# Cross-attention in another order: the exchange product between two query products, the sine product after masking, the context copy later

## The edit

In TensorE's list the exchange product moves from behind both query products to between them, in the six steps, and the scores wait for the low part of the rotated query after their first three matmuls, not ahead of them. In VectorE's list the sine product moves from behind the low part of the transposed probabilities to right behind masking, and in the turn the low part of the rotated query moves from ahead of that of the transposed probabilities to behind that of the query. In ScalarE's list the context copy of the next batch moves behind the copy of the transposed probabilities, and in the turn the copies of the rotated query move to behind the query copy. No instruction is added or removed.

```diff
--- before.py
+++ after.py
@@ -1030,9 +1030,9 @@
                         exps(unit, b)
                         query(pair, j + 1)
                         rope(unit, pair, j + 1)
+                        probs_t(unit, b)
                         if a == CONTEXT_AT:
                             context(nxt)
-                        probs_t(unit, b)
                         exps(unit, a + 2)
                     norm_t(nxt, 0)
                     mixed(pair, HP - 2)
@@ -1049,10 +1049,10 @@
                     mixed(pair, HP - 1)
                     plain_rope(pair, HP + 1)
                     exps(unit, H)
-                    rope(unit, pair, HP + 1)
                     probs_t(unit, H)
                     exps(unit, H + 1)
                     query(pair, HP + 1)
+                    rope(unit, pair, HP + 1)
                     latent_rows(nxt)
                     probs_t(unit, H + 1)
                     exps(unit, H + 2)
@@ -1186,8 +1186,8 @@
                         a, b = 2 * j, 2 * j + 1
                         mixed(pair, j - 1)
                         masked(unit, b)
+                        rotated(pair, j + 1)
                         probs_t(unit, a)
-                        rotated(pair, j + 1)
                         normalize(unit, b)
                         query(pair, j + 1)
                         rope(unit, a + 2)
@@ -1220,10 +1220,10 @@
                     rotated(pair, HP + 1)
                     normalize(unit, H)
                     masked(unit, H + 1)
-                    rope(unit, H + 2)
                     probs_t(unit, H)
                     normalize(unit, H + 1)
                     query(pair, HP + 1)
+                    rope(unit, H + 2)
                     probs_t(unit, H + 1)
                     masked(unit, H + 2)
                     v.wait_ge(res_in, now.done(16, 16))
@@ -1372,11 +1372,12 @@
                     n = h % 2
                     pe.wait_ge(s_masked, unit.done(h - 1))
                     pe.wait_ge(qa_lo, pair.done(h // 2))
-                    pe.wait_ge(qr_lo, unit.done(h))
                     for t in range(ST):
                         rows = slice(t * P, (t + 1) * P)
                         bank = s_ps[:, t * S:(t + 1) * S]
                         product(pe, bank, [w[:, n, rows] for w in q], [w[:] for w in kt], True, False)
+                        if t == 0:
+                            pe.wait_ge(qr_lo, unit.done(h))
                         pe.matmul(bank, qr[n][:, rows], kr[0][:], start=False, stop=False)
                         last = pe.matmul(bank, qr[n][:, rows], kr[1][:], start=False, stop=True)
                     last.then_inc(s_mm, 1)
@@ -1442,8 +1443,8 @@
                         scores(unit, pair, b)
                         probs_t(unit, a)
                         query(pair, j + 1, 0)
+                        swapped(pair, j + 1)
                         query(pair, j + 1, 1)
-                        swapped(pair, j + 1)
                         if j == 1:
                             pe.wait_ge(out_ready, now.done(1, SEED))
                         projected(pair, a - 2, both)
```

## The program it belongs to

```python
kv_c = kv @ W_kvc
q_c = q @ W_dq
q_nope = (q_c @ W_uq).reshape(b, lq, H, HD).transpose(0, 2, 1, 3)
q_rope = _rope((q_c @ W_qr).reshape(b, lq, H, R).transpose(0, 2, 1, 3), lq)
k_nope = (kv_c @ W_uk).reshape(b, lk, H, HD)
v = (kv_c @ W_uv).reshape(b, lk, H, HD)
k_rope = _rope(kv_c @ W_kr, lk)
scores = (jnp.einsum('bhqd,bkhd->bhqk', q_nope, k_nope) + jnp.einsum('bhqr,bkr->bhqk', q_rope, k_rope)) * scale
good = (k_ids <= qs) & (k_ids >= qs - LOOKBACK)
attn = jax.nn.softmax(jnp.where(good[:, None, :, :], scores, NEG), axis=-1)
out = jnp.einsum('bhqk,bkhd->bqhd', attn, v).reshape(b, lq, H * HD)
return out @ W_o
```

## The kernel as it stood

| | before |
|---|---|
| median of 3 runs | 3246.49 us |
| profiled execution: its time, its span | 3246.34 us, 3244.5 us |
| mean granted TensorE clock | 0.963 |
| TensorE busy | 3020.1 us, 93% |
| VectorE busy | 2177.2 us, 67% |
| ScalarE busy | 1615.7 us, 50% |
| GpSimd busy | 713.2 us, 22% |
| DMA, mean over the span | 46 GB/s |

### One profiled run, no edit

The page is one execution under the profiler, slowest core; times in us unless marked ns, Lnnn a source line. Parts: engine busy times, 40 slices in busy tenths (PEclk is TensorE's granted clock), DMA queues, the critical chain, the costliest instruction groups (busy, mean ns, idle before and its releaser), DMA issues. The chain is left out here.

```text
span 3244.5 us, 60256 instructions
## 1 busy us (share of the span) xinstructions
PE 3020.1 (93%) x19878; PEld 2708.2 (83%) x19878; DVE 2177.2 (67%) x6588; ACT 1615.7 (50%) x4336; POOL 713.2 (22%) x738
## 2 busy tenths in 40 slices
PE   5999999999999994899999999999999996869798
PEld 5889889898889883888888888888888886858697
DVE  5666666666666664677777777777777776684333
ACT  4444444444444443555555555555555553423354
POOL 1000000000000000333333333333333331006266
PEclk8999999999999997999999999999999997589899
DMA  3000000000000004000000000000000004303366
GB/s 133 20 19 19 19 19 19 26 32 19 19 19 19 19 19 152 21 26 26 26 26 26 26 26 26 13 26 26 26 18 21 26 26 149 112 32 120 130 166 152
DMA packets 87523, 149.71 MB, mean 46 GB/s; under 512 B 10511, under 2 KB 24463, under 8 KB 86977
## 3 DMA queue, kind: packets, MB, share of 16 engines
q1 hardware_dynamic: 77328, 132.38, 11.6%
q0 software_dynamic: 10160, 16.93, 2.4%
HBM read 97.88 MB, written 60.70 MB: 49 GB/s over the span
## 5 line engine op out<-in xcount | busy, mean ns | idle before, releaser
L989 ACT ACTIVATE b_pr<-b_pr,b_top 128x256 f32<-128x256 f32 x518 | 259.6, 502 | 237.9 <-DVE b_top L1129 237.5
L544 POOL TENSOR_TENSOR a_res<-a_res,a_bp 128x512 f32<-128x512 f32 x32 | 40.9, 1280 | 1112.5 <-DVE a_pr L449 1112.5
L1272 POOL TENSOR_TENSOR b_qp_lo<-b_qplain,b_qp_hi 128x256 fp32r<-128x256 f32 x130 | 95.6, 736 | 759.8 <-ACT b_qplain L971 759.8
L340 ACT ACTIVATE a_pr<-a_pr,a_top 128x128 f32<-128x128 f32 x259 | 104.2, 402 | 282.0 <-DVE a_top L439 282.0
L1129 DVE CUSTOM_DVE_ANT_0 b_pr<-b_s_ps,b_mask 128x256 f32<-128x256 f32 x518 | 198.6, 420 | 46.9 <-PE b_s_ps L1381 39.6
L1144 DVE TENSOR_TENSOR b_pt_lo<-b_t_ps,b_pt_hi 128x512 fp32r<-128x512 f32 x258 | 178.3, 691 | 54.2 <-ACT b_pt_hi L995 39.9
L995 ACT ACTIVATE b_pt_hi<-b_t_ps 128x512 fp32r<-128x512 f32 x258 | 154.0, 597 | 116.3 <-PE b_t_ps L1391 113.9
L103 PE MATMUL b_o_ps<-b_wvo_hi,b_z_hi 128*128 128x512 f32 x512 | 210.3, 411 | 0.0
L103 PE MATMUL a_o_ps<-a_wp_hi,a_y_hi 128*128 128x512 f32 x512 | 204.3, 399 | 0.0
L105 PE MATMUL a_o_ps<-a_wp_hi,a_y_lo 128*128 128x512 f32 x512 | 202.8, 396 | 0.0
L104 PE MATMUL a_o_ps<-a_wp_lo,a_y_hi 128*128 128x512 f32 x512 | 202.1, 395 | 0.0
(11 more groups left out here) (374 smaller groups left out, 11032.6 us busy)
## 6 DMA issues: line engine op xcount, KB each, us to landing
e_xin<-xg SPq DMA_DIRECT2D x8, 1300.0 KB, 9.9
b_xin<-x SPq DMA_DIRECT2D x18, 512.0 KB, 3.9
b_ctr<-in_ctx_t SPq DMA_DIRECT2D x18, 512.0 KB, 4.7
xg<-s_zeros SPq DMA_DIRECT2D x7, 1300.0 KB, 16.2
a_xin<-in_x SPq DMA_DIRECT2D x17, 512.0 KB, 3.3
a_res<-in_x SPq DMA_DIRECT2D x16, 512.0 KB, 4.0
x<-a_res SPq DMA_DIRECT2D x16, 512.0 KB, 2.7
b_res<-x SPq DMA_DIRECT2D x16, 512.0 KB, 3.6
```

Of the source, the lines that this page charges most:

```text
L989: last = act.activation(pr[n][:, t, :], pr[n][:, t, :], ACT.Exp, bias=top[n][:, t:t + 1], scale=-1.0, accum_out=rsum[n][:, t:t + 1])
```

## A guess before measuring

TensorE, 93% busy, was taken as the bound; context copy 0.8, turn 0.5 and usual step 0.3 us sum to 1.6 us per batch, 26 us over 16 batches: 3246.5 less 26 is 3220.5, predicted 3221 us, range 3210 to 3238.

## On the chip

The edit saved 1.3% of the run time.

The kernel with the change took 3202.65 us (median of 4 runs, 3198.51 to 3210.9) against 3246.3 us before (median of 4): 43.7 us less, ratio 0.9871 with a 95% interval of 0.9858 to 0.9885. The forecast was 3221 us, with a range from 3210 to 3238 us, so the way was right and the gain, 25 us, was sized too small.

A forecast was written before the change was run, and what follows sets the result against it.

The forecast's parts named there:

- TensorE is the bound and only waits can be won: Cross-attention: TensorE is 93% busy, its products without gaps but for short waits; the change can only win or lose such waits.
- The context copy: Once per batch, ScalarE's 1.06 us context copy precedes the transposed probabilities' copy; moving it behind gains about 0.8 us per batch.
- The turn: Between batches, moving ScalarE's rotation copies behind the query copy brings the exponentials forward some 0.7 us; gain 0.5 us per batch.
- the 0.2 us that were set aside: In the turn, left for a new wait because the moved rotation copies delay the next probability copy.
- the moved wait of the scores keeps the move free: In the turn, letting scores start ahead of the low rotated query keeps moving the rotation copies free; no separate size.
- The usual step: Exchange product 0.6 us earlier frees ScalarE and VectorE sooner, taking most of 28 waits of 0.2 us: 0.3 us per batch.
- The strongest way to the other side: In 96 steps, TensorE might wait 0.4 us for GpSimd's low part: 38 us, about 3258 us; chance of slower 0.05.

## Review

### Why the prediction was right in its way and too small in its size

The main cause of the 43.7 us is that the rotation of the queries comes earlier in the six steps of a batch (each step does one pair of heads), so that ScalarE's rotation copies, and in the fourth step the context copy behind them, no longer hold up the copy of the transposed probabilities, for which the mixing product waits. In the third step that copy began 0.93 us after the start of the transposition before, behind the rotation copies, and 0.64 us after it with the change, when ScalarE had been idle for 0.83 us. With only the exchange and the sine product moved, in these steps, the kernel took 3219.48 us, 27 us less than before (ratio 0.9915, 0.9892 to 0.9939). The turn, the stretch between the steps of two batches, is the second cause: with its moves alone the kernel took 3232.61 us, 13.9 us less. Moving the context copy on top of these brings nothing that the traces show: the batch is 1.81 us shorter with the exchange and sine product moved, 0.79 us with the turn's moves, and 2.57 us with everything. No kernel was run with these two moves and the context copy left in its place; that it brings nothing rests on the sum, 2.60 against 2.57 us.

**"TensorE is the bound and only waits can be won."** Right. The products, the clock (0.963 and 0.964) and the compute instructions of every engine are the same, and a batch went from 86.78 to 84.21 us by TensorE's waits alone.

**"The context copy: about 0.8 us per batch."** The wait was there, and moving the copy alone took 0.92 us per batch and 9.9 us off. But in this change the move was not needed: with the exchange and sine product moved, and the copy in its old place, the fourth step, where the context copy stands, was as short (9.68 us) as with both (9.70 us). The context copy only held up the probabilities because the rotation copies ahead of it were late. The sum counted the right stretch, and did not see that the earlier rotation removes the same wait by itself, so that the two gains do not add.

**"The turn: 0.5 us per batch."** Right mechanism, 0.79 us measured. The idle time of 0.96 us that the list showed ahead of the second transposition was 1.15 us by the starts (the projections ahead of it took 2.53 us from start to start, where six at 0.23 us take 1.38), and 0.88 us of it went. The last scores' stretch, which ends where the mixing product can start, grew by 0.18 us, about the 0.2 us that were set aside, but the transposition's own stretch fell by 0.09. That the moved wait of the scores keeps the move free is not tested by itself; ahead of the turn's first scores it brought nothing (0.72 and 1.33 us became 0.59 and 1.45).

**"The usual step: 0.3 us per batch."** This is the step that failed most: a term of 0.3 us that measured 0.85. Leaving out the fourth step, the stretches from the second transposition to the end of the mixing product became 1.5 us per batch shorter, and 0.6 us came back ahead of the first transposition (0.75 with the fourth); by whole steps, the five are 0.85 us shorter. With 0.91 us in the fourth step and 0.76 in the turn, where 0.8 and 0.5 were forecast, that is 2.5 of the 2.57 us. The forecast had added up the waits that the profile's list of TensorE's waits showed, 28 of 0.2 us in 1,200 us, which are 0.39 us per batch, and taken most of them. But a product of 128x256 is drawn 0.28 us long, and the next can start 0.12 us after it; the idle time is counted from the drawn end. So every such wait is listed 0.16 us short, as the fourth step's, 1.03 us by the starts and 0.87 in the list, and one under 0.16 us shows as nothing. The first three steps, in which the list had no wait at all, had scores of 1.27 to 1.47 us ahead of the mixing product against 1.18 after the change. The Trainium skill says in "Perfetto Trace Analysis", ahead of its first section, that matmul busy time is a bad metric for judging how close a kernel is to roofline, because matmuls are pipelined. The traces agree: the same 19878 products were busy 16 us less after the change, though nothing in them had changed.

**What the forecast did not have at all.** It counted 0.6 us for the earlier exchange product. The addition on GpSimd also became 0.51 us shorter, 0.74 us in place of 1.25, since VectorE's normalizing multiplication no longer starts just ahead of it: with the sine product ahead of the low part of the probabilities, that low part stands between them, and their collision is gone. The multiplication now starts 0.55 us after the addition, and takes 0.73 in place of 0.69 us. The sum of the rotated query was thus ready about 1.1 us earlier against the transposition of the same step (the addition ended 3.9 us after that transposition's start before, and 2.8 us after). With the exchange product moved alone the multiplication paid in the addition's place, 1.25 us, and the kernel gained 9.6 us; with the sine product moved alone the collision was gone too, but VectorE waited 0.96 us for the exchange product, normalization came late, and the kernel lost 8.4 us. How the 1.81 us divide between the order and the collision can't be said from these runs, as no kernel had both products early and the collision left.

**What was given back.** After the change the first transposition of a step waits for masking, exponentials and normalization of its head, 0.75 us per batch, which the mixing product's old wait for the low part of the probabilities had covered. With one projection of each step also moved behind the scores, to give that chain 0.69 us more, the wait was gone (the stretches that held it became 0.84 us shorter), but the batch fell by 0.34 us only, to 83.87 us: in the last two steps the scores then waited for the rotated query, 0.33 us more in each than in the others.

**"The strongest way to the other side: the exchange product waits for GpSimd."** It did not come. In the third step after the change GpSimd's low part ended at 2021.39 and the exchange product started at 2021.76, right behind the query product; the forecast had left 0.5 us of slack there, and 0.37 were left.

### What to carry to other kernels

Where one engine's instructions overlap in the drawing, size a wait from the distance between starts against the same distance where nothing waits, not from the idle time that is listed; here the list showed a quarter of what the usual steps held. Two edits that shorten the same chain do not add up, and two halves of one reordering may each be worth little or less than nothing alone: the sine product moved earlier in VectorE's list paid only when the exchange product that it waits for was moved earlier too, and cost 8.4 us without. Before counting on a shorter chain, look for the next chain that the old wait had covered.

### What the runs showed of the hardware

GpSimd's addition of two SBUF operands (128x256) takes 0.74 us beside a VectorE operation that reads PSUM and one SBUF operand, and 1.25 us when VectorE's multiplication of two SBUF operands began 0.04 us ahead of it: over all eight traces, from 1400 to 2600 us, every addition that began 0.02 to 0.05 us behind the multiplication took 1.24 to 1.27 us. With the exchange product moved alone the addition began 0.03 to 0.07 us ahead in 95 pairs of that stretch, took 0.74 us each time, and the multiplication 1.22 to 1.26 in place of 0.69 us. The Trainium skill states this in "SBUF — State Buffer", section "Who interferes with whom": a VectorE instruction with two SBUF inputs contends with a GpSimd instruction that reads SBUF, the port pair that they share is an exclusive lock, and the issue order decides who blocks. The traces agree, in both directions. What was not expected is how finely it turns here: a shift of 0.08 us in the order of the two starts moved 0.5 us from one engine's chain to the other's in each step.
